# Returning expert rows by indirect scatter of whole tiles, and folding the first bias into the first weights, in a one-core graph-attention and top-2 mixture-of-experts kernel

## What was changed

- The result of an expert tile is stored to `ys` in tile order up to tile 87. SyncE loads each of these tiles back into one of six buffers `zr`, and GpSimd scatters its 128 rows into `sums`, whose row for a node is 3 x 256 floats: the residual row and the two experts' rows. From tile 88 on GpSimd scatters straight from `yb`. This takes the place of the two gathers per node tile.
- For this, each row dispatched to `xs` carries two more floats (258 in place of 256), and VectorE computes the row of `sums` to return to, `back_to`, one column per expert tile.
- A node tile is combined from one load of 128 rows of 768 floats (`load_parts`), in five buffers (`CR`) in place of seven.
- The first bias's one-row product is gone: the row's last element is 1, the weights' last row holds the bias, and the original last row is subtracted from the other rows, by eight broadcast products and eight subtractions of 128x1024 in the first stage.
- There the ring of transposed tiles has three PSUM banks in place of four, and the order of the weights' splits is changed.

```diff
-RING = 4
+RING = 3
-YR = 3
-CR = 7
+YR = 4
+CR = 5
+ZR = 6
-BEHIND = 8
-PACE = 0.72
+STORED, RETURN, RATE, BEHIND, GAP, PACE = 88, 66, 0.39, 5, 3, 0.5
...
+    XW = D + 2
+    xs = nc.dram_tensor("dispatched_rows", [XS_ROWS, XW], F32).ap()
+    ys = nc.dram_tensor("expert_rows", [STORED * P, D], F32).ap()
+    sums = nc.dram_tensor("sums", [NP, 3 * D], F32).ap()
+    returned = sums.rearrange("n (i d) -> (n i) d", i=3)
...
+        for q in range(TILES):
+            ZSLOT.append(max(RETURN + q * RATE if q < STORED else V[q] + BEHIND, ZSLOT[-1] if ZSLOT else 0))
         for k in range(NT):
-            COMB.append(max(V[complete(k) - 1] + BEHIND, COMB[-1] + PACE if COMB else 0))
+            COMB.append(max(ZSLOT[complete(k) - 1] + GAP, COMB[-1] + PACE if COMB else 0))
...
+            def load_result(j):
...
+                if j >= ZR:
+                    sp.wait_ge(z_out[j % ZR], 16 * (j // ZR))
+                sp.wait_ge(p_yst[j % YR], 16 * (j // YR + 1))
+                sp.dma_start(zr[j % ZR], ys[j * P:(j + 1) * P, :]).then_inc(z_in[j % ZR], 16)
+
+            def load_parts(k):
                 c = k % CR
...
+                for s in range(ZR):
+                    sp.wait_ge(z_out[s], 16 * len(range(s, min(complete(k), STORED), ZR)))
+                if complete(k) > STORED:
+                    for s in range(YR):
+                        sp.wait_ge(p_ysent[s], 16 * len([q for q in range(STORED, complete(k)) if q % YR == s]))
                 if k >= CR:
                     sp.wait_ge(c_st[c], 16 * (k // CR))
-                sp.dma_start(xr[:, c, :], tile_rows(x2d, k)).then_inc(c_x2[c], 16)
+                sp.dma_start(parts_of[c], tile_rows(sums, k)).then_inc(c_in[c], 16)
 
             def store_out(k):
                 sp.wait_ge(c_done, k + 1)
-                sp.dma_start(tile_rows(out, k), xr[:, k % CR, :]).then_inc(c_st[k % CR], 16)
+                sp.dma_start(tile_rows(out, k), parts_of[k % CR][:, 0:D]).then_inc(c_st[k % CR], 16)
...
             for s in range(END):
...
-                while stored < NT and COMB[stored] + 1 < s:
-                    store_out(stored)
-                    stored += 1
-                    if reloaded < NT:
-                        reload_x2(reloaded)
-                        reloaded += 1
+                while fetched < STORED and ZSLOT[fetched] <= s:
+                    load_result(fetched)
+                    fetched += 1
+                while taken < NT and COMB[taken] <= s + 1:
+                    if taken >= CR:
+                        store_out(stored)
+                        stored += 1
+                    load_parts(taken)
+                    taken += 1
...
-            def combine(k):
...
-                for i in range(TOP):
-                    pool.indirect_dma_start(gx[:, c + i * GT, 0:D].bitcast(I32), None, ys,
-                                            bass.IndirectOffsetOnAxis(posi[:, k, i:i + 1], 0),
-                                            bounds_check=XS_ROWS - 1, oob_is_err=False).then_inc(c_y[c], 16)
+            def send_result(j):
+                if j < STORED:
+                    rows, sent = zr[j % ZR], z_out[j % ZR]
+                    pool.wait_ge(z_in[j % ZR], 16 * (j // ZR + 1))
+                else:
+                    rows, sent = yb[:, j % YR, :], p_ysent[j % YR]
+                    pool.wait_ge(p_yout, j + 1)
+                pool.wait_ge(s_off, j + 1)
+                pool.indirect_dma_start(returned, bass.IndirectOffsetOnAxis(back_to[:, j:j + 1], 0), rows, None,
+                                        bounds_check=3 * NP - 1, oob_is_err=False).then_inc(sent, 16)
...
+            def less_row(e):
...
+                dve.tensor_tensor(rows, rows, bank[RING][:, :].unsqueeze(1).to_broadcast([P, KC, HID]), ALU.subtract
+                                  ).then_inc(s_less, 1)
...
             def x_low(j):
...
+                dve.scalar_tensor_tensor(back_to[:, j:j + 1], xin[:, j % XR, D + 1:XW], expert_of[:, j:j + 1],
+                                         xin[:, j % XR, D:D + 1], ALU.is_equal, ALU.add).then_inc(s_off, 1)
...
             def combine(k):
                 c = k % CR
-                v = xr[:, c, :]
-                dve.wait_ge(c_x2[c], 16 * (k // CR + 1))
-                dve.wait_ge(c_y[c], 32 * (k // CR + 1))
-                dve.scalar_tensor_tensor(v, gx[:, c, 0:D], cw[:, 0, k:k + 1], v, ALU.mult, ALU.add).then_inc(c_half, 1)
+                v = parts_of[c]
+                dve.wait_ge(c_in[c], 16 * (k // CR + 1))
+                dve.scalar_tensor_tensor(v[:, 0:D], v[:, 2 * D:3 * D], cw[:, 0, k:k + 1], v[:, 0:D], ALU.mult, ALU.add
+                                         ).then_inc(c_half, 1)
...
             def first_product(j, at):
...
-                pe.matmul(o, oh[:, j:j + 1].to_broadcast([P, P]), br[:, 0:HID], start=False, stop=False)
                 pe.wait_ge(p_xlo, j + 1)
```

More of the change, by code:

```diff
@@ L243, in gnn_moe @@
         oh = sb("oh", [P, P], F32R)
+        tok = sb("tok", [P, GT])
+        far2 = sb("far2", [P, 2])
+        expert_of = sb("expert_of", [P, TILES])
+        back_to = sb("back_to", [P, TILES], I32)
+        pair = sb("pair", [P, E], F32R)
         br = sb("bias_rows", [P, HID + D], F32R)
@@ L246, in gnn_moe @@
         xr = sb("xr", [P, GT, D])
+        free = gx[:, :, :].rearrange("p t c -> p (t c)")
+        zr = [free[:, i * D:(i + 1) * D] for i in range(ZR)]
+        flat = xr[:, :, :].rearrange("p t c -> p (t c)")
+        parts_of = [flat[:, i * 3 * D:(i + 1) * 3 * D] for i in range(2)]
+        parts_of += [free[:, (ZR + i * 3) * D:(ZR + i * 3 + 3) * D] for i in range(CR - 2)]
         btmp = gx[:, 10:13, :].rearrange("p t c -> p (t c)")[:, 0:HID + D]
@@ L268, in gnn_moe @@
         xTlo = sb("xTlo", [P, 2, KC * P], F32R)
-        xin = sb("xin", [P, XR, D])
+        xin = sb("xin", [P, XR, XW])
         hTlo = sb("hTlo", [P, 2, HID], F32R)
@@ L279, in gnn_moe @@
         s_w = [sem(f"s_w{e}") for e in range(E)]
-        s_whi, s_wlo, s_brows, s_bhi, s_blo = (sem(k) for k in ("s_whi", "s_wlo", "s_brows", "s_bhi", "s_blo"))
+        s_whi1, s_whi2, s_wlo, s_brows, s_bhi, s_blo, s_row, s_less = (
+            sem(k) for k in ("s_whi1", "s_whi2", "s_wlo", "s_brows", "s_bhi", "s_blo", "s_row", "s_less"))
         s_const, s_wcat, s_attn, s_gw, s_gb, s_edge, s_gwr = (
@@ L291, in gnn_moe @@
         s_gath = [sem(f"s_gath{i}") for i in range(SLOTS)]
+        s_brow = [sem(f"s_brow{i}") for i in range(2)]
         s_steps, s_b2 = sem("s_steps"), sem("s_b2")
@@ L303, in gnn_moe @@
             sem(k) for k in ("p_xT", "p_xhi", "p_xlo", "p_h", "p_gelu", "p_hT", "p_hhi", "p_hlo", "p_y", "p_yout"))
-        c_x2 = [sem(f"c_x2{i}") for i in range(CR)]
-        c_y = [sem(f"c_y{i}") for i in range(CR)]
+        c_in = [sem(f"c_in{i}") for i in range(CR)]
+        z_in = [sem(f"z_in{i}") for i in range(ZR)]
+        z_out = [sem(f"z_out{i}") for i in range(ZR)]
+        p_ysent = [sem(f"p_ysent{i}") for i in range(YR)]
+        s_off, s_far, s_padded = sem("s_off"), sem("s_far"), sem("s_padded")
         c_st = [sem(f"c_st{i}") for i in range(CR)]
@@ L324, in row_bank @@
         def row_bank(i):
-            return bank[RING + i % PRING]
+            return bank[RING + 1 + i % PRING]
         rank_bank = bank[7][:, 0:GT * E]
@@ L329, in gnn_moe @@
         oh_bank = bank[7][:, 512 - P:512]
+        expert_bank = bank[7][:, P:2 * P]
         square_bank = bank[7][:, P - 32:P - 32 + D]
@@ L371, in ranks_slot, with result_buffer @@
             return FIRST_RANKS[g] if g in FIRST_RANKS else (BASES[g] + RANKS, BASES[g] + ONE_HOT)
+        def result_buffer(engine, j):
+            if j >= YR and j - YR < STORED:
+                engine.wait_ge(p_yst[j % YR], 16 * (j // YR))
+            elif j >= YR:
+                engine.wait_ge(p_ysent[j % YR], 16 * len(range(j - YR, STORED - 1, -YR)))
         def load_x(engine, g):
@@ L434, in _ @@
                     sp.wait_ge(s_xin[0], 16 * XN[0])
-                    sp.dma_start(xs[E * CAP:XS_ROWS, :].rearrange("(t p) c -> p t c", p=P), xr[:, 0:DUMMIES, :]
-                                 ).then_inc(s_dummies, 16)
+                    sp.wait_ge(s_far, 1)
+                    rows = xs[E * CAP:XS_ROWS, :].rearrange("(t p) c -> p t c", p=P)
+                    sp.dma_start(rows[:, :, 0:D], xr[:, 0:DUMMIES, :]).then_inc(s_dummies, 16)
+                    for i in (1, 2):
+                        sp.dma_start(sums[n:NP, i * D:(i + 1) * D], x[n:NP, :]).then_inc(s_padded, 16)
+                    for q in range(DUMMIES):
+                        sp.dma_start(rows[:, q, D:XW], far2[:, :]).then_inc(s_dummies, 16)
             def pads():
                 sp.wait_ge(s_fill, 1)
+                sp.wait_ge(s_far, 2)
                 for e in range(E):
                     r = sp.value_load(filled_i[0:1, e:e + 1], min_val=e * CAP, max_val=e * CAP + NP)
-                    sp.dma_start(xs[ds(r, P), :], xr[:, 0, :]).then_inc(s_pads, 16)
```

(188 more changed lines are left out.)

23 lines of the change are left out of this document (4 added, 19 removed).

## The computation

```python
# x: 6250 x 256; src, dst: 200000 edges, of which the output uses the first 6250
def gnn(x, edge_index, weight, attn_l, attn_r):      # 4 heads of 64
    xt = (x @ weight).reshape(-1, 4, 64)
    row, col = edge_index
    alpha = softmax(leaky_relu(einsum('ehd,hd->eh', xt[row], attn_l)
                             + einsum('ehd,hd->eh', xt[col], attn_r), 0.01), axis=1)
    tmp = einsum('nh,nhd->nd', alpha[:n], xt[col[:n]])
    return broadcast_to(tmp[:, None, :], (n, 4, 64)).reshape(n, 256)

def ffn(xf, gate_w, gate_b, W1, b1, W2, b2):         # 8 experts, 256 -> 512 -> 256
    probs = softmax(xf @ gate_w + gate_b)
    top2_vals, top2_idx = top_k(probs, 2)
    cw = zeros(N, 8) with top2_vals at top2_idx
    return sum over e of cw[:, e] * (gelu(xf @ W1[e] + b1[e]) @ W2[e] + b2[e])

x = x + gnn(layernorm(x), stack([src, dst]), ...)
x = x + ffn(layernorm(x), ...)
```

## Where the time went without the edit

| Quantity | Before |
|---|---|
| Median of three executions | 632.56 us (631.0 to 633.27) |
| Profiled execution: its time, its span | 629.09 us, 627.4 us |
| TensorE matmul busy | 498.1 us, 79% of the span |
| VectorE / ScalarE / GpSimd busy | 355.1 / 304.8 / 309.8 us |
| DMA moved | 114.97 MB, mean 183 GB/s |
| Chain that ended last | PE 59%, DVE 10%, DMA 10%, issue 7%, POOL 6% |

### Profiler output for the unedited kernel

One profiled execution on the slowest core, in us unless ns is written; L12 is line 12 of the kernel. 1 busy time (PEld: TensorE's weight loads), 2 busy tenths in 40 slices (PEclk: granted clock), 3 DMA queues, 4 the chain that ended last, 5 costly groups with the idle time before them and its releaser, 6 DMA issues.

```text
span 627.4 us, 13331 instructions
## 1 busy us (share of the span) xinstructions
PE 498.1 (79%) x3181; PEld 434.3 (69%) x3181; DVE 355.1 (57%) x1170; ACT 304.8 (49%) x680; POOL 309.8 (49%) x352
## 2 busy tenths in 40 slices
PE   4678999595103999999999999999999999998000
PEld 4455667384102888989989998999999999997000
DVE  1683872046762776766866756533334467777532
ACT  2475775254523658666666676444444444442000
POOL 6500228475077775774774704400000777777773
PEclk9799999698555999999999999999999999999555
DMA  7918998743246465473583533532223578988862
GB/s 254 361 64 285 308 293 267 254 121 101 99 160 194 125 189 196 157 240 109 168 254 110 163 131 118 183 102 69 69 68 123 153 228 266 272 255 252 278 203 87
DMA packets 84871, 114.97 MB, mean 183 GB/s; under 512 B 12932, under 2 KB 72780, under 8 KB 84672
## 3 DMA queue, kind: packets, MB, share of 16 engines
q1 hardware_dynamic: 49136, 54.98, 27.8%
q0 software_dynamic: 13440, 34.36, 18.3%
q10 hardware_dynamic: 22224, 24.78, 11.5%
HBM read 64.69 MB, written 49.47 MB: 182 GB/s over the span
## 4 chain that ended last, share of the span: by engine, by line
PE 59%; DVE 10%; DMA 10%; issue 7%; POOL 6%; ACT 5%; ACTq 1%; SPq 1%; POOLq 0%; DVEq 0%
PE bank L1361 7%; PE bank L1366 7%; PE bank L1392 7%; PE bank L1362 7%; PE bank L1386 7%; PE bank L1387 6%; PE bank L1375 6%; PE bank L1240 5%; PE bank L1278 4%; PE bank L1363 3%; POOL dispatched_rows L602 3%; DMA xa<-x 2%; DMA xr<-x,edge 2%; DMA xin<-dispatched_rows 2%; DMA gx<-expert_rows,posi 2%
## 5 line engine op out<-in xcount | busy, mean ns | idle before, releaser
L616 POOL DMA_INDIRECT gx<-expert_rows,posi x98 | 100.3, 1024 | 116.9 <-DMA expert_rows<-yb 92.6
L602 POOL DMA_INDIRECT dispatched_rows<-gx,posi x98 | 101.7, 1038 | 93.5 <-issue 35.4
L1176 DVE TENSOR_TENSOR xTlo<-bank,xThi 128x256 fp32r<-128x256 f32 x105 | 44.5, 424 | 138.5 <-ACT xThi L734 136.9
L1386 PE MATMUL bank<-w2hi,hThi 128*128 x420 | 105.4, 283 | 0.2 <-ACT yb L749 0.2
L1387 PE MATMUL bank<-w2lo,hThi 128*128 x420 | 104.9, 282 | 0.0
L743 ACT ACTIVATE hb<-bank 128x512 f32<-128x512 f32 x105 | 62.8, 598 | 72.8 <-PE bank L1366 72.8
L1361 PE MATMUL bank<-w1hi,xThi 128*128 x210 | 93.0, 443 | 1.3 <-ACT xThi L734 0.4
L734 ACT ACTIVATE xThi<-bank 128x256 fp32r<-128x256 f32 x105 | 40.2, 383 | 101.8 <-PE bank L1240 99.5
L1362 PE MATMUL bank<-w1lo,xThi 128*128 x210 | 83.9, 399 | 0.0
L1183 DVE TENSOR_TENSOR hTlo<-bank,hThi 128x512 fp32r<-128x512 f32 x105 | 71.9, 684 | 20.6 <-ACT hThi L755 20.0
L1386 PEld LDWEIGHTS bank<-w2hi,hThi 128*128 128x128 f32 x420 | 79.5, 189 | 4.8 <-issue 0.4
(11 more groups left out here) (203 smaller groups left out, 825.8 us busy)
## 6 DMA issues: line engine op xcount, KB each, us to landing
xin<-dispatched_rows SPq DMA_DIRECT2D x105, 128.0 KB
expert_rows<-yb ACTq DMA_DIRECT2D x105, 128.0 KB
xa<-x SPq DMA_DIRECT2D x7, 896.0 KB, 8.9
gnn_rows<-gx ACTq DMA_DIRECT2D x7, 896.0 KB, 4.7
xr<-gnn_rows SPq DMA_DIRECT2D x49, 128.0 KB, 3.8
out<-xr SPq DMA_DIRECT2D x49, 128.0 KB, 3.2
xr<-x ACTq DMA_DIRECT2D x5, 896.0 KB, 7.1
transformed_rows<-xt SPq DMA_DIRECT2D x7, 604.0 KB, 4.3
```

The source lines that it names most:

```text
L602: pool.indirect_dma_start(xs, bass.IndirectOffsetOnAxis(posi[:, k, i:i + 1], 0), gx[:, SLOT[k], 0:D], None, bounds_check=XS_ROWS - 1, oob_ ...
L616: pool.indirect_dma_start(gx[:, c + i * GT, 0:D].bitcast(I32), None, ys, bass.IndirectOffsetOnAxis(posi[:, k, i:i + 1], 0), bounds_check=X ...
L1386: pe.matmul(o, lhs, weights(w2hi, at, c * D, D), start=c == 0, stop=False)
```

## Forecast, written ahead of the run

TensorE, then the tail's combining, set the end: TensorE gains 23 us, but tail loads from about 505 us, five by 515, then 44 steps of 2.6 us and about 12 us give 641, hence 643 us; range 618 to 664.

## Measured

The edit cost 18.4% of the run time.

The changed kernel takes 748.6 us (median of four executions, 747.55 to 750.16), against 632.32 us for the kernel before: a ratio of 1.184, 95% interval 1.1797 to 1.1883. It is 116 us slower: in the predicted direction, and far above the predicted range.

A forecast was written before the change was run, and what follows sets the result against it.

The forecast's parts named there:

- The main cause of the slowdown: Tail: SyncE handles tiles serially, each load waiting for the store just issued from the same buffer; 2.3 us per tile at least.
- 2.6 us per step: Tail: estimated time per node tile, the store queuing behind a load three times as large; 44 steps end at 629 us.
- the store's landing: Tail: a store lands after 1.8 us; with 0.43 us to issue a load, 2.3 us per tile at the least.
- The start of the tail: Combining starts at slot 98.6 of 110, about 505 us, where gathers began near 486 us; five tiles loaded by 515 us.
- the preparation of the weights: First stage: the longer preparation stays hidden there, a condition for TensorE's last product ending near 550 us.
- The gain of 0.24 us per slot: TensorE: dropping the one-row product saves 0.24 us of each 3.72 us slot, 23 us over some 97 saturated slots.
- The range: Whole kernel: 643 us predicted, 8 times in 10 between 618 and 664 us.
- the 12 us granted: End of the kernel: last load, combination and store and the program's close add about 12 us, a span of 641 us.
- The case for the other side: Tail: stores land in 1.7 us, start slots earlier, pitch 2.1 us, TensorE's 23 us count fully: about 620 us; faster 0.30.
- a scatter: GpSimd: 98 gathers become 105 scatters of about the same 1.0 us, begun earlier, so its work hardly changes.
- the last expert tiles: VectorE, waiting in order for the tail's loads, delays these tiles, but that hides under the load and store chain.

The follow-up runs named there:

- the fold alone: Kernel before with only the first bias folded into the weights' last row (one-row product gone, ring of three, gathers kept): 630.74 us, ratio 0.9968.

## Afterwards

### Why the prediction was right in its direction and wrong in its size

**The main cause of the slowdown was named, and sized too small.** The change makes SyncE issue the store of node tile k-5 and then wait for that store to land before it issues the load of tile k into the same buffer. In the tail it spent 67 of 90 us in that wait. With the store issued two steps earlier, and nothing else changed, the kernel took 667.8 us in place of 748.6 us: the order costs 81 us of the 116 us.

**The term that failed most: 2.6 us per step were forecast, 3.88 us came.** The prediction took the store's landing from the end of the kernel before, 1.8 us, and added 0.43 us for the issue of a load, 2.3 us in all; it raised this to 2.6 us for the larger load in front of the store. The store landed after 3.4 us. The 1.8 us fitted another situation: it is the median of the last stores, and three of the six landings that the trace has for them are of stores issued after the kernel's last load had gone out. Over all 49 stores, most of them with loads and gathers around them, the page of the kernel before gives a median of 3.2 us:

```profile
out<-xr SPq DMA_DIRECT2D x49, 128.0 KB, 3.2
```

The changed kernel issues each store 0.37 us behind a load of 384 KB. With that load cut to 128 KB, in the same order, the store landed after 2.1 us, the step was 2.47 us and the time 686.6 us. From the sixth load to the last the changed kernel took 170 us, where 44 steps of 2.6 us, 114 us, were forecast: 56 us more. The Trainium skill (DMA: Bandwidth & Descriptors, "Queues, rings and completion order") says that all DMAs of SyncE go into its own rings and that a ring's descriptors are consumed in order; the two landings, 3.4 and 2.1 us, agree with that. Whether order in the queue explains all of the 1.3 us between them, or traffic in DRAM a part of it, no run tells; the store was not tried on another queue.

**The start of the tail came 42 to 55 us later than forecast.** The prediction placed the first load of a node tile at about 505 us and the sixth at about 515 us; they came at 547.2 and 569.6 us. Three terms were missed:

- The first stage did not hide the preparation of the weights. The first expert tile's GELU came 13 us later (136.8 against 123.6 us). The eight subtractions alone keep VectorE busy for 9.7 us.
- The gain of 0.24 us per slot was counted for 97 slots, 23 us. It came nearly in full only where TensorE never waited: between the GELUs of tiles 62 and 97 the changed kernel needed 122.3 us, the kernel before 129.9 us, 7.6 us less in 35 slots. Between tiles 7 and 53, where TensorE stood still at times, it was 2.1 us less in 46 slots (176.1 against 178.2 us). Between tiles 53 and 62 the changed kernel even lost 3.9 us (37.8 against 33.9 us): TensorE stood still for 3.4 us until 427 us for a tile whose load had waited until the rows that pad each expert's last tile were written. With the fold alone in the kernel before, the time was 630.7 us, a ratio of 0.9968 (0.9935 to 1.0): the fold is worth about nothing.
- GpSimd returns the tiles strictly in order. Tiles from 88 on keep their result buffer until GpSimd has come through the 88 tiles fetched back from DRAM, so VectorE waited 16.6 us for a buffer, with the first combination right behind it in its program.

With the stores two steps ahead and the return begun three slots earlier, that wait fell to 2.7 us and the kernel took 652.0 us.

**What remains of the slowdown, 20 us, was only bounded.** In that best variant the first combination still comes at 542.6 us, against 500.8 us before: the gathers could begin once 77 tiles were stored, while the combination now begins only once 77 tiles have been stored, fetched back and scattered one by one. The step of 2.18 us is shorter than the 2.48 us of the gathers, and returns 14 us of those 42 us. Of the 28 us left, 4 us come back after the last combination, and the profiled execution of the kernel before was 3 us below its median. The step is near the DMA's pace: with the stores two steps ahead alone, the DMA engines were busy 89% of the time from 600 to 650 us, at 278 GB/s; the changed kernel moves 137.4 MB where the one before moved 115.0 MB. The stores two steps ahead with loads cut to a third gave 647.0 us in one execution, still above the kernel before, so bytes alone are not the rest. The late start was not taken away altogether in any run.

**The range failed with the two terms together.** 56 us of steps and 55 us of start, less 5 us by which the time after the last load was shorter than the 12 us granted, are the 106 us between forecast and result. The case for the other side, a step of 2.1 us, needed stores to land in 1.7 us. Two smaller terms held: a scatter cost GpSimd 0.98 us where about 1.0 us was forecast, and the last expert tiles, which VectorE's waits delayed to 639 us, lay hidden under the loads and stores that went on to 745 us.

### What to carry to other kernels

In a ring of buffers, count how many steps lie between the store that frees a buffer and the load that takes it: a sequencer that issues both in order and finds none between them waits for the whole landing in every step. By the program's order more buffers would not change that; only five were run. Here issuing the store two steps earlier, with the same five buffers, was worth 81 us. A landing time read from a trace holds for what stood around the transfer there: a store of 128 KB took 1.8 us at the end of the kernel before, 2.1 us right behind a load of 128 KB and 3.4 us right behind one of 384 KB.

### What was not expected of the hardware

A store of 128 KB issued 0.37 us behind a load on the same sequencer lands after 2.1 us when the load has 128 KB and after 3.4 us when it has 384 KB: 1.3 us for 256 KB more, or about 200 GB/s, in a tail in which next to nothing else was moved. With the store two steps ahead, so that more loads and stores overlapped, the same transfers ran at 278 GB/s over 50 us, with a store's landing at 3.1 us; here the time of one transfer said little of the rate that several together reached.
